# Edge passes of a graph network: VectorE's drains replaced by waits on its own counts, with another order of its work

**Trace summary.** One profiled execution on the slowest core, in us unless ns is written; L12 is line 12 of the kernel. 1 busy time (PEld: TensorE's weight loads), 2 busy tenths in 40 slices (PEclk: granted clock), 3 DMA queues, 4 the chain that ended last, 5 costly groups with the idle time before them and its releaser, 6 DMA issues. The chain is left out here.

```text
span 7625.2 us, 198769 instructions
## 1 busy us (share of the span) xinstructions
PE 6050.6 (79%) x49346; PEld 4575.7 (60%) x49347; DVE 4472.0 (59%) x13823; ACT 2351.1 (31%) x4895; POOL 3065.2 (40%) x3216
## 2 busy tenths in 40 slices
PE   0488888888888568898888888849429999994867
PEld 0366666666666346666666666537219999984756
DVE  5466666666666556666666666641345666654111
ACT  0144444444444124444444444300003333330000
POOL 0276666666666256666666666600000000000000
PEclk9999999999999689999999999969558999986979
DMA  1244444444344144443433443329002211213848
GB/s 40 64 97 96 104 97 97 97 96 96 95 97 104 32 94 101 97 98 96 96 97 96 105 98 95 82 84 321 8 0 76 71 72 67 76 51 122 292 140 281
DMA packets 794730, 768.08 MB, mean 101 GB/s; under 512 B 389381, under 2 KB 730157, under 8 KB 782133
## 3 DMA queue, kind: packets, MB, share of 16 engines
q1 hardware_dynamic: 672791, 583.75, 26.6%
q0 software_dynamic: 102400, 105.06, 7.7%
q10 hardware_dynamic: 19488, 78.68, 2.7%
HBM read 678.14 MB, written 88.81 MB: 101 GB/s over the span
## 5 line engine op out<-in xcount | busy, mean ns | idle before, releaser
L661 POOL DMA_INDIRECT gat_rows<-rows_scr,gat_idx x3200 | 3059.6, 956 | 1779.1 <-issue 1261.0
L864 PE MATMUL gat_counts<-adj_hot_key,adj_hot_lo 128*128 128x392 bf16 x2416 | 809.2, 336 | 355.9 <-DVE adj_hot_key L705 211.4
L802 ACT ACTIVATE gat_weightsT<-gat_tps 128x512 f32<-128x512 f32 x800 | 478.0, 598 | 1815.2 <-PE gat_tps L914 1802.0
L705 DVE TENSOR_SCALAR adj_hot_key<-adj_iota_key,adj_winbase,adj_key 128x392 bf16<-128x392 int16 x2416 | 972.2, 402 | 0.0
L704 DVE TENSOR_SCALAR adj_hot_lo<-adj_iota_lo,adj_low 128x128 bf16<-128x128 int16 x2416 | 636.6, 263 | 564.6 <-issue 561.9
L904 PE MATMUL gat_sps<-gat_relu,gat_att 128*128 128x256 f32 x3200 | 907.3, 406 | 0.0
L864 PEld LDWEIGHTS gat_counts<-adj_hot_key,adj_hot_lo 128*128 128x128 bf16 x2416 | 231.2, 96 | 1054.2 <-DVE adj_hot_key L705 581.7
L921 PE MATMUL gat_aps<-gat_rows,gat_weightsT 128*128 128x65 f32 x6400 | 804.1, 269 | 0.0
L921 PEld LDWEIGHTS gat_aps<-gat_rows,gat_weightsT 128*128 128x128 f32 x6400 | 778.5, 192 | 0.0
L788 ACT ACTIVATE gat_weights<-gat_masked,gat_newtop 128x512 f32<-128x512 f32 x800 | 577.4, 722 | 621.2 <-DVE gat_newtop L755 611.1
L1319 PE MATMUL at_o<-at_v,at_wt 128*128 128x65 f32 x4802 | 694.6, 292 | 70.6 <-DVE at_wt L1374 68.9
(11 more groups left out here) (321 smaller groups left out, 8174.5 us busy)
## 6 DMA issues: line engine op xcount, KB each, us to landing
gcn_sum_adj<-adj_scr SPq DMA_DIRECT2D x686, 224.0 KB, 4.0
gat_dstb<-dst_scr SPq DMA_DIRECT2D x800, 128.0 KB
gat_ea<-in_ea SPq DMA_DIRECT2D x800, 128.0 KB
gin_sum_adj<-adj_scr SPq DMA_DIRECT2D x343, 224.0 KB, 4.0
at_adj<-adj_scr SPq DMA_DIRECT2D x49, 1568.0 KB, 6.6
adj_scr<-adj_tiles ACTq DMA_DIRECT2D x48, 1568.0 KB
gat_rows<-rows_scr,gat_idx POOLq DMA_INDIRECT x3200
gat_xr<-xr_scr SPq DMA_DIRECT2D x1600, 24.0 KB
```

What stands on the lines that cost most here:

```text
L661: pool.indirect_dma_start(rows[:, u, c, 0:ROW], None, rows_d, bass.IndirectOffsetOnAxis(ap=idx[:, u, c:c + 1], axis=0)).then_inc(s_g[u], 16)
L705: dve.tensor_scalar(plan.hot_key[:, slot, :], plan.iota_key[:], plan.winbase[:, bass.ds(w, 1)], plan.key[:, bass.ds(c, 1)], ALU.add, ALU.i ...
L864: return pe.matmul(bank[:, 0:WD * NT], plan.hot_lo[:, slot, :], plan.hot_key[:, slot, :], start=start, stop=False)
```

**Starting point.**

| | before |
|---|---|
| median of 3 runs | 7623.14 us (7619.7 to 7624.69) |
| the profiled execution, its own time | 7626.92 us |
| span of its profile | 7625.2 us |
| TensorE busy | 6050.6 us (79%) |
| VectorE busy | 4472.0 us (59%) |
| ScalarE busy | 2351.1 us (31%) |
| GpSimd busy | 3065.2 us (40%) |
| gathers of source rows, GpSimd | 3200 of 956 ns each |
| masked scores, VectorE | 800 of 750 ns each |
| one-hot key tiles, VectorE | 2416 of 402 ns each |
| mean granted TensorE clock | 0.922 of full speed |

**Task.**

```python
def _gatv2(x, src, dst, edge_attr, Wl, bl, Wr, br, We, att, bo):
    xl = x @ Wl.T + bl
    xr = x @ Wr.T + br
    e = edge_attr @ We.T
    m = xl[src] + xr[dst] + e
    score = jnp.where(m > 0, m, NEG_SLOPE * m) @ att
    smax = jax.ops.segment_max(score, dst, num_segments=N)
    es = jnp.exp(score - smax[dst])
    denom = jax.ops.segment_sum(es, dst, num_segments=N)
    alpha = es / (denom[dst] + 1e-16)
    out = jax.ops.segment_sum(alpha[:, None] * xl[src], dst, num_segments=N)
    return out + bo

h = jax.nn.relu(_gatv2(x, src, dst, edge_attr, Wl1, bl1, Wr1, br1, We1, att1, bo1))
h = _instance_norm(h)
h2 = jax.nn.relu(_gatv2(h, src, dst, edge_attr, Wl2, bl2, Wr2, br2, We2, att2, bo2) + x @ Wskip.T + bskip)
```

**Change tried.** The old maximum is no longer copied at the head of a visit but just before the accumulation, which now stands ahead of the masked scores. The new maximum is copied to the table at the head of the next visit. Three drains a visit go; in their place VectorE waits on semaphores that its own instructions raise (`top`, `topped`, `olded`). The waits for `message` and `weight` go. The register loads for the window and for the next pair of codes are issued right behind the masked scores; the table of codes is two entries longer so that the last load reads a defined value.

```diff
--- before.py
+++ after.py
@@ -557,10 +557,11 @@
 
 
 
-    names = ("masked", "message", "fifth", "relu", "score", "top", "weight", "turned", "evac", "sum", "acc")
+    names = ("masked", "message", "fifth", "relu", "score", "top", "weight", "turned", "evac", "sum", "acc",
+             "topped", "olded")
     s = {n: k.sem(f"{tag}_{n}") for n in names}
     delay = {"masked": 0, "message": 0, "fifth": 0, "relu": 1, "score": 1, "top": 2, "weight": 2, "turned": 2, "evac": 2,
-             "sum": 3, "acc": 4}
+             "sum": 3, "acc": 4, "topped": 3, "olded": 2}
     s_loaded = k.sem(tag + "_loaded")
     s_ld = [k.sem(f"{tag}_in{j}") for j in range(RING)]
 
@@ -584,7 +585,7 @@
 
     with ExitStack() as own:
         sb = lambda n, sh, d=F32: k.sb(f"{tag}_{n}", sh, d, own)
-        codes = sb("codes", [1, VTAB], I16)
+        codes = sb("codes", [1, VTAB + 2], I16)
         idx = sb("idx", [P, RING, GC], I32)
         rows = sb("rows", [P, RING, GC, D + 1])
         dstb = sb("dstb", [P, RING, GE], I16)
@@ -612,7 +613,7 @@
 
         @block.sync
         def _(sp):
-            sp.dma_start(codes[:], code_d.rearrange("(a b) -> a b", a=1)).then_inc(s_tab, 16)
+            sp.dma_start(codes[:, 0:VTAB], code_d.rearrange("(a b) -> a b", a=1)).then_inc(s_tab, 16)
             sp.dma_start(we[:], we_d).then_inc(s_w, 16)
             sp.dma_start(att[:], att_d).then_inc(s_w, 16)
             sp.wait_ge(s_tab, 16)
@@ -664,6 +665,7 @@
 
         @block.vector
         def _(dve):
+            dve.memset(codes[:, VTAB:], IDLE)
             dve.memset(rows[:], 1.0)
             dve.memset(hit[:], 0.0)
             dve.memset(none[:], 0.0)
@@ -685,7 +687,7 @@
             dve.wait_ge(s_w, 32)
             dve.tensor_scalar(att[:], att[:], -1.0, None, ALU.mult)
             dve.drain().then_inc(s_set, 1)
-            for n in ("masked", "relu", "top", "acc"):
+            for n in ("masked", "relu", "top", "acc", "topped", "olded"):
                 dve.sem_inc(s[n], FREE)
             dve.wait_ge(s_set, 3)
             dve.wait_ge(s_tab, 16)
@@ -698,6 +700,7 @@
             pair_turn, here = dve.alloc_register(tag + "_dve_pairs"), dve.alloc_register(tag + "_dve_chunk")
             span = [here, dve.alloc_register(tag + "_dve_span")]
             dve.reg_mov(pair_turn, 1)
+            dve.reg_load(pair, words[0:1, 0:1])
 
             def hot(slot, w):
                 c = dve.snap(here, min_val=0, max_val=NCH + SPARE - 1)
@@ -708,10 +711,9 @@
             def count_edges(step):
 
                 w = step + w_first
-                pairs = window_chunks(dve, span, w)
                 dve.wait_ge(s_used[0], step + 1)
                 hot(0, w)
-                with dve.Fori(0, pairs):
+                with dve.Fori(0, dve.snap(span[1], min_val=1, max_val=NCH // 2)):
                     turn = dve.snap(pair_turn, min_val=1, max_val=1 << 24)
                     for b in range(2):
                         dve.reg_add(here, here, 1)
@@ -723,22 +725,19 @@
                 tiles = [dve.snap(r, min_val=0, max_val=IDLE) for r in carry]
                 for u in range(TURN):
                     step = i * TURN + u
-                    if u % 2 == 0:
-                        dve.reg_load(pair, words[0:1, bass.ds(i * (TURN // 2) + u // 2, 1)])
-                    else:
+                    if u % 2 == 1:
                         dve.reg_alu(pair, pair, 16, ALU.logical_shift_right)
                     dve.reg_alu(fresh[u], pair, CODE - 1, ALU.bitwise_and)
                     tiles.append(dve.snap(fresh[u], min_val=0, max_val=IDLE))
                     t = tiles[-1]
-                    tm, ta = tiles[-3], tiles[-5]
+                    tb, tm, ta = tiles[-4], tiles[-3], tiles[-5]
                     node = iota_node[:, bass.ds(t, 1)]
                     near = dstb[:, bass.ds((i & 1) * TURN + u, 1), :].rearrange("p a e -> p (a e)")
 
-                    dve.drain()
-                    dve.tensor_copy(oldtop[:, (u - 2) % 4:(u - 2) % 4 + 1], top[:, bass.ds(tm, 1)])
+                    dve.wait_ge(s["top"], count("top", step, 3))
                     dve.wait_ge(s_loaded, step + 1)
-                    dve.wait_ge(s["message"], count("message", step, 4))
                     dve.nop(nofuse=True)
+                    dve.tensor_copy(top[:, bass.ds(tb, 1)], newtop[:, (u - 3) % 2:(u - 3) % 2 + 1]).then_inc(s["topped"], 1)
                     dve.tensor_scalar(hit[:, u % 4, :], near, node, None, ALU.is_equal)
                     dve.tensor_scalar(miss[:, u % 4, :], near, node, FAR, ALU.not_equal, ALU.mult
                                       ).then_inc(s["masked"], 1)
@@ -747,19 +746,24 @@
                     j = (u - 1) % 2
                     dve.tensor_tensor(relu[:, j, :], mps[j][:, 0:GE // 2], relu[:, j, :], ALU.max).then_inc(s["relu"], 1)
 
-                    dve.drain()
-                    dve.wait_ge(s["score"], count("score", step, 2))
-                    dve.wait_ge(s["weight"], count("weight", step, 4))
+                    dve.wait_ge(s["topped"], count("topped", step, 3))
+                    dve.wait_ge(s["sum"], count("sum", step, 4))
                     dve.nop(nofuse=True)
                     j, o = (u - 2) % 2, (u - 2) % 4
-                    dve.tensor_tensor_reduce(masked[:, j, :], sps[j][:], miss[:, o, :], 1.0, oldtop[:, o:o + 1],
-                                             ALU.add, ALU.min, accum_out=newtop[:, j:j + 1]).then_inc(s["top"], 1)
-                    dve.wait_ge(s["sum"], count("sum", step, 4))
+                    dve.tensor_copy(oldtop[:, o:o + 1], top[:, bass.ds(tm, 1)]).then_inc(s["olded"], 1)
                     a = acc[:, bass.ds(ta, 1), :].rearrange("p a f -> p (a f)")
                     dve.scalar_tensor_tensor(a, a, shrink[:, u % 4:u % 4 + 1],
                                              aps[:, 0:D + 1], ALU.mult, ALU.add).then_inc(s["acc"], 1)
-                    dve.drain()
-                    dve.tensor_copy(top[:, bass.ds(tm, 1)], newtop[:, j:j + 1])
+
+                    dve.wait_ge(s["olded"], count("olded", step, 2))
+                    dve.wait_ge(s["score"], count("score", step, 2))
+                    dve.nop(nofuse=True)
+                    dve.tensor_tensor_reduce(masked[:, j, :], sps[j][:], miss[:, o, :], 1.0, oldtop[:, o:o + 1],
+                                             ALU.add, ALU.min, accum_out=newtop[:, j:j + 1]).then_inc(s["top"], 1)
+                    if woven:
+                        window_chunks(dve, span, step + w_first)
+                    if u % 2 == 1:
+                        dve.reg_load(pair, words[0:1, bass.ds(i * (TURN // 2) + u // 2 + 1, 1)])
 
                     if woven:
                         count_edges(step)
```

**Estimate beforehand.** The prediction took GpSimd as the bound after the change, about 5.21 us a visit: 5.54 - 5.21 = 0.33 us on 800 visits, 264 us, so 7623 - 264 = 7359 us, range 7285 to 7460 us.

**After the run.** The edit saved 5.2% of the run time.

The changed kernel takes 7223.08 us, median of 4 runs (7221.3 to 7227.76), beside 7621.42 us for the kernel before (now the median of 4 runs): 398 us less, ratio 0.9481 with a 95% interval of 0.9464 to 0.9497.

The account below looks back on a forecast made before the run.

Parts of the forecast that it names:

- VectorE's serial order: In the edge passes before the change, VectorE's order of instructions sets the pace; TensorE's one-hot loads wait 0.74 us a visit.
- the gap of 0.64 us ahead of the first one-hot tile: VectorE's issue gap in an ordinary visit; most of it goes with drains out and register loads beside the masked scores.
- a gap of 1.34 us in one visit of four: VectorE's longer issue gap ahead of the first one-hot tile, claimed for one visit of four; most of it goes.
- GpSimd as the new bound: Edge passes after the change: GpSimd's transfers and own issue, 5.15 us, plus a little issue, about 5.21 us a visit.
- The 0.06 us of further issue: The little issue at first gathers that now wait, taking GpSimd from 5.15 to about 5.21 us a visit.
- TensorE, no longer held by VectorE, could go at 4.8 us a visit: TensorE alone in the edge passes: 5.54 - 0.74 = 4.8 us a visit, below GpSimd's floor.
- the case that the loads are not hidden: Masked scores start 0.5 us later, one-hot tiles about 0.05 us a visit later: 7665 us; chance of slower 0.04.

**Why the prediction was right in direction and too small.**

**The main cause of the measured gain is the place of the register loads.** Before the change VectorE's sequencer loaded the window's number of chunks (0.30 us, then its arithmetic and the loop's set-up) behind the visit's last drain, so at a time when the engine had nothing to run. That idle time, 0.74 us a visit (79.9 us in 108 visits), stood ahead of the one-hot tiles that TensorE needs. With those loads and the load of the next pair of codes, which stood at the head of each second visit, moved to right behind the issue of the 0.75 us of masked scores, and with every drain, copy and the order left as before, the kernel took 7254.9 us: 364 of the 398 us. How the 364 us divide between the two loads isn't shown, nor what the other 34 us are. The counter-test agrees: the changed kernel with only the drain behind the masked scores put back, so that its loads are exposed again, took 7851.15 us, 628 us more; how much of that is the drain's own time wasn't separated.

**Right: VectorE's serial order, not its amount of work, set the pace, and the gap of 0.64 us ahead of the first one-hot tile would close.** VectorE's busy time went from 4472.0 to 4446.3 us only, and the gap is gone in each second visit. The page "VectorE: DVE Perf Modes" of the Trainium skill, in "Rules for kernel authors", advises for chained VectorE operations to minimize their number and not that of semaphores. The trace agrees on the semaphores: the changed kernel waits on seven ahead of the one-hot tiles of a visit where it waited on six, and its one-hot tile follows the masked scores with a gap of at most 0.12 us in each second visit between 1200 and 1800 us. The number of operations hardly moved (13823 and 13825) while 398 us went.

**Misread: a gap of 1.34 us in one visit of four.** The trace of the kernel before has such a gap in 49 of 784 visits, one in sixteen, and in each of those the register load itself took 0.90 to 1.04 us instead of 0.30. The sum didn't use this share, so the forecast doesn't suffer from it.

**Also removed, and worth little: the drains themselves.** The two drains of a visit that have no such load right behind them, put back into the changed kernel, cost 61 us, 0.08 us a visit. A drain of 771 ns in the queue costs little where the next instruction would wait for the engine anyway; it costs much where something that only the sequencer does stands behind it. The page "Perfetto Trace Analysis" of the Trainium skill, in "Sequencer-only Instruction (DRAIN, etc)", puts such an instruction on the sequencer alone; this agrees with the profile, which lists the drain of 771 ns under the queue of VectorE's sequencer and not as an operation of VectorE.

**Wrong: GpSimd as the new bound, at 5.15 us of its own time and a little issue, 5.21 us a visit.** This term, which gave the forecast its time, was too large by 0.17 us a visit and made the forecast gain 134 us too small. The prediction took the 145.0 us of "issue" ahead of the gathers as GpSimd's own time, since the profile names no releaser for most of it. But the first gather of a visit may only start when the sum of an older visit has freed its buffer. Two lines of the timeline of the kernel before show it:

```profile
1209.14 1.00 PE L921 MATMUL gat_aps<-gat_rows,gat_weightsT 128*128 128x65 f32 x8
...
1210.90 0.94 POOL L661 DMA_INDIRECT gat_rows<-rows_scr,gat_idx  x1 [0.57 <-issue]
```

The sum ends at 1210.14 us and the gather starts 0.76 us later. That distance to the sum that frees the buffer is the same 0.76 us in 100 of 108 visits between 1200 and 1800 us, and in all 118 of a kernel with three gathers a visit, where GpSimd plainly waits. So a gap of 0.57 us, where two gathers of one visit lie 0.30 us apart, was in truth a wait for TensorE. GpSimd's own time is 4 x (0.956 + 0.305) = 5.04 us, and the changed kernel shows it: between 1200 and 1800 us no gap is over 0.31 us. The 0.06 us of further issue in the forecast came from no row, and nothing of it is seen.

Even 5.04 us isn't the bound, though it lies just under the 5.07 us of a visit. With three gathers a visit, which leaves GpSimd 1.6 us idle a visit, the kernel took 7247.97 us, no less than the changed kernel. And in the changed kernel TensorE waited for gathered rows only at the start of each pass, here between 250 and 600 us and between 2500 and 3000 us, 148.7 us in all, where it was 148.8 us before:

```profile
PE gat_mps L893 <- DMA gat_rows<-rows_scr,gat_idx: 74.5, 1, 74.5
...
PE gat_mps L893 <- DMA gat_rows<-rows_scr,gat_idx: 74.2, 1, 74.2
```

**Wrong: that TensorE, no longer held by VectorE, could go at 4.8 us a visit.** The 4.8 us were the old visit less all of the 0.74 us for which TensorE's weight loads wait on VectorE. After the change those loads still wait 81.6 us in 600 us, as long as before (80.0 us), with a visit 0.50 us shorter, so that wait isn't what the change took away. VectorE still holds TensorE: a visit takes 4.87 us where one register is loaded behind the masked scores, and 5.27 us where two are and 0.45 us of idle time are left. With the second load moved to where VectorE waits for the sum anyway (and three gathers, so that GpSimd is out of the way), the time fell from 7247.97 to 7051.26 us. With TensorE's sum shortened by 0.22 us instead, it fell to 7064.51 us. With all four gathers neither was run, and GpSimd's 5.04 us a visit would leave little to gain. So in the visits with two loads the bound is the loop from sum to accumulation, masked scores, one-hot tile, counts and the next sum, and not one engine; the others go nearly at TensorE's own pace, as the shortest visits of 4.7 us suggest.

The two errors didn't cancel. The forecast took the larger of two bounds, so the 4.8 us never entered it. Had GpSimd's own time been read as 5.04 us, the same sum would have given 0.50 us a visit and 7223 us, but by luck: the pace is set by the loop, which happens to lie within 0.03 us of it.

**The way in which it might have ended slower was real.** The prediction gave 7665 us for the case that the loads are not hidden, as the masked scores now stand behind the sum. With the drain put back behind them the kernel took 7851.15 us, 232 us over the kernel before (7618.84 us beside it). So the loss was more than five times the 42 us that the prediction gave. The new order is good only because the loads are hidden. That the order gains anything of its own isn't shown: the old order with all three drains and the loads moved took 7254.9 us, the new order with two of the drains 7283.78 us.

**What to carry to other kernels.**

Look at what an engine's queue does while the engine runs its longest instruction: register loads, their arithmetic and loop set-up belong right behind the issue of that instruction, and a drain ahead of them turns each into idle time. Before an engine's "issue" time is taken as its floor, compare the smallest gap between two like instructions with the gap at the place that has a semaphore wait. The difference can be a wait; a fixed distance to the instruction that releases it, here 0.76 us, shows that it is. A wait of weight loads needn't be time that TensorE loses: here it stayed at 80 us in 600 us while each visit got 0.5 us shorter.

**What the runs showed of the hardware.**

A register load from on-chip memory on VectorE's queue took 300 to 326 ns in all 118 cases of 600 us after the change, and it runs beside a VectorE instruction that was issued ahead of it. Before the change the median was the same, 305 ns, but the longest took 982 ns:

```profile
L580 DVEq TENSOR_LOAD <-adj_wtab x108: 299/305/982, 1200.7 to 1797.3; - x108
```

```profile
L581 DVEq TENSOR_LOAD <-adj_wtab x118: 300/305/326, 1203.7 to 1795.7; - x118
```

The long ones come in every sixteenth visit in the kernel before and nearly vanish (one of 784) in the changed one. Their cause stays open, and so does the reason for their going. The place behind the masked scores alone isn't it, as with the other two drains put back, and the loads left there, 24 of 784 were still over 0.4 us. A rough estimate of what they cost in idle time before the change is 49 x (1.34 - 0.70) = 31 us, with 0.70 us as the gap in the usual visits.

GpSimd's gathers went at 956 ns each in both kernels, with 0.30 us between two of them, though VectorE's busy share between 1200 and 2000 us rose from 69% to 76%.
